# Two stages of a transformer layer: weight-scale sums split over VectorE and ScalarE, layer-norm statistics issued one tile ahead

## The edit

In the first reading of w1 and of w2 the odd chunks' sums of absolute values are done by ScalarE (an activation with Abs, whose sum over the row goes to accum_out, and whose element output goes to a scratch tile), and the even ones' by VectorE as before. Each load queue waits only for the engine that read its own buffer. In the first layer norm the statistics of tile i+1 are issued on VectorE ahead of the bias of tile i.

```diff
--- before.py
+++ after.py
@@ -253,23 +253,37 @@
                 nb = DH // width
                 nbatch = nchunk // nb
                 bw = nb * width
-                redv = []
+                redv = [0] * max(2, nbatch)
                 sv.wait(SY)
                 sv.wait(G)
+                ss.wait(SY)
+                ss.wait(G)
+                last_s = 0
                 for c in range(nbatch):
+                    sl = c % 2
+                    eng = SY if sl == 0 else G
                     if c >= 2:
-                        sv.wait(SY, redv[c - 2])
-                        sv.wait(G, redv[c - 2])
-                    eng = SY if c % 2 == 0 else G
-                    lv = dstg[c % 2].inc(eng.dma_start(
-                        stg[c % 2][:, 0:bw].rearrange("p (c n) -> p c n", n=width),
+                        if sl == 0:
+                            sv.wait(eng, redv[c - 2])
+                        else:
+                            ss.wait(eng, redv[c - 2])
+                    lv = dstg[sl].inc(eng.dma_start(
+                        stg[sl][:, 0:bw].rearrange("p (c n) -> p c n", n=width),
                         src_h[c * nb * 128:(c + 1) * nb * 128, :].rearrange(
                             "(c p) n -> p c n", p=128)), 16)
-                    dstg[c % 2].wait(V, lv)
-                    redv.append(sv.inc(V.tensor_reduce(
-                        nrm[:, c % 16:c % 16 + 1], stg[c % 2][:, 0:bw],
-                        axis=AX.X, op=OP.add, apply_absolute_value=True)))
+                    if sl == 0:
+                        dstg[sl].wait(V, lv)
+                        redv[c] = sv.inc(V.tensor_reduce(
+                            nrm[:, c % 16:c % 16 + 1], stg[sl][:, 0:bw],
+                            axis=AX.X, op=OP.add, apply_absolute_value=True))
+                    else:
+                        dstg[sl].wait(S, lv)
+                        ss.wait(S)
+                        redv[c] = last_s = ss.inc(S.activation(
+                            qh16[:, 0:bw], stg[sl][:, 0:bw], AF.Abs,
+                            accum_out=nrm[:, c % 16:c % 16 + 1]))
                 sv.wait(V)
+                ss.wait(V, last_s)
                 sv.inc(V.tensor_reduce(nrm[:, 20:21], nrm[:, 0:nbatch],
                                        axis=AX.X, op=OP.add))
                 sv.wait(TE)
@@ -368,9 +382,17 @@
                         xr[i][:], x_h[s, i * 128:(i + 1) * 128, :]), 16) for i in range(3)]
                     tcv = [0, 0]
                     lnuse = [0, 0]
+                    stats_v = {}
+
+                    def ln1_stats(i_):
+                        dxr[i_ % 3].wait(V, xload[i_])
+                        stats_v[i_] = ln_stats(xr[i_ % 3][:], (i_ % 4) * 4)
+
+                    ln1_stats(0)
                     for i in range(NT128):
-                        dxr[i % 3].wait(V, xload[i])
-                        r_ap, mb_ap, mbv_ = ln_chain(xr[i % 3][:], (i % 4) * 4)
+                        if i + 1 < NT128:
+                            ln1_stats(i + 1)
+                        r_ap, mb_ap, mbv_ = ln_fin((i % 4) * 4, stats_v[i])
                         sv.wait(S, mbv_)
                         if i >= 2:
                             st.wait(S, lnuse[i % 2])
```

## What the kernel has to compute

```python
x = x + layernorm(attn(layernorm(x), cos, sin, wq, bq, wk, wv, bv, wo, bo))   # x: 16 x 2048 x 1024
x = x + layernorm(ffn(layernorm(x), w1, conv_w, conv_b, w2))

def layernorm(x, eps=1e-5):
    return (x - mean(x, -1)) / sqrt(var(x, -1) + eps)
def weight_quant(w):                      # w1: 4096 x 1024, w2: 1024 x 4096, float32
    scale = 1.0 / clip(mean(abs(w)), 1e-5)
    return clip(round(w * scale), -1, 1) / scale
def ffn(x, w1, conv_w, conv_b, w2):
    h = act_quant(x) @ weight_quant(w1).T
    h = silu(depthwise_conv3(h) + conv_b)
    return act_quant(h) @ weight_quant(w2).T
```

## Baseline

| | before |
|---|---|
| time, median of 2 runs | 4697.21 us (4695.84 to 4698.58) |
| profiled execution's own time | 4694.42 us |
| its span, slowest core (core 6) | 4692.9 us |
| spans of the 8 cores | 4667.9 to 4692.9 us |
| TensorE matmul busy | 2826.3 us (60%) |
| VectorE busy | 2053.9 us (44%) |
| ScalarE busy | 1847.2 us (39%) |
| 120 to 190 us (first reading of w1) | VectorE 36.56 us busy, ScalarE 0.00, 240 GB/s |
| 430 to 510 us (first layer norm) | VectorE 37.17 us busy, ScalarE 15.86, TensorE 11.12, 105 GB/s |

### One profiled run, no edit

The page is one execution under the profiler, slowest core; times in us unless marked ns, Lnnn a source line. Parts: engine busy times, 40 slices in busy tenths (PEclk is TensorE's granted clock), DMA queues, the critical chain, the costliest instruction groups (busy, mean ns, idle before and its releaser), DMA issues. The chain is left out here.

```text
span 4692.9 us, 42067 instructions; the slowest of 8 cores (4667.9 to 4692.9 us)
## 1 busy us (share of the span) xinstructions
PE 2826.3 (60%) x12214; PEld 1056.7 (23%) x12366; DVE 2053.9 (44%) x3536; ACT 1847.2 (39%) x2155; POOL 51.7 (1%) x94
## 2 busy tenths in 40 slices
PE   0000387888882221778888852228885886376777
PEld 0000232222220111332222211113332332132333
DVE  1442443464645444344465654434443444334333
ACT  0113235887871221338787832112221221424232
POOL 0000000000000000000000000000000000100000
PEclk9999998999996665999898976659997997688888
DMA  7777100000001222000000002231111111433231
GB/s 202 248 263 237 60 28 7 3 3 5 3 5 43 68 69 74 34 21 1 5 3 5 3 14 71 73 135 41 50 50 54 50 50 38 158 103 97 99 117 68
DMA packets 154953, 311.69 MB, mean 66 GB/s; under 512 B 65445, under 2 KB 98277, under 8 KB 150630
## 3 DMA queue, kind: packets, MB, share of 16 engines
q1 hardware_dynamic: 139946, 235.54, 15.2%
q0 software_dynamic: 14784, 73.44, 4.7%
HBM read 206.16 MB, written 98.60 MB: 65 GB/s over the span
## 5 line engine op out<-in xcount | busy, mean ns | idle before, releaser
L693 ACT ACTIVATE ptil<-sc,negM 128x1024 bf16<-128x1024 f32 x1024 | 1043.9, 1148 | 209.2 <-PE sc L632 209.1
L706 PE MATMUL accB<-ptil,vres 128*65 128x512 bf16 x1024 | 398.6, 389 | 58.2 <-DVE tmpB L716 58.2
L629 PE MATMUL sc<-qres,kres 64*128 64x512 bf16 x1024 | 396.4, 388 | 52.8 <-ACT ptil L693 4.5
L702 PE MATMUL accA<-ptil,vres 128*65 128x512 bf16 x1024 | 425.5, 415 | 0.9 <-ACT ptil L693 0.8
L632 PE MATMUL sc<-qres,kres 64*128 64x512 bf16 x1024 | 407.7, 399 | 0.0
L1177 PE MATMUL p2a<-w2q,ring 128*128 128x512 bf16 x1004 | 237.8, 397 | 181.2 <-DVE outt L1194 154.6
L159 ACT ACTIVATE stat<-stat 128x1 f32<-128x1 f32 x128 | 25.9, 203 | 708.7 <-DVE stat L154 708.6
L1003 ACT ACTIVATE hsb<-pcA,convb_s 128x512 bf16<-128x512 f32 x128 | 88.0, 687 | 524.3 <-PE pcA L994 476.1
L866 PE MATMUL pw<-ident,xqtm 128*128 128x128 bf16 x256 | 32.4, 306 | 417.4 <-DVE xqtm L857 417.4
L970 PE MATMUL pwA<-xqd,w1q 128*128 128x512 bf16 x1004 | 242.7, 382 | 46.8 <-DVE hsc L979 45.3
L714 DVE COPY lbufB<-accB 1x512 f32<-1x512 f32 x64 | 43.8, 685 | 486.5 <-PE accB L706 483.6
(11 more groups left out here) (200 smaller groups left out, 4210.0 us busy)
## 6 DMA issues: line engine op xcount, KB each, us to landing
hs_sp<-hsb SPq DMA_DIRECT2D x64, 512.0 KB, 2.6
ring<-hs_sp SPq DMA_DIRECT2D x8, 4096.0 KB, 15.1
wstg<-w1t SPq DMA_DIRECT2D x8, 2048.0 KB, 11.3
wstg<-w1t POOLq DMA_DIRECT2D x8, 2048.0 KB, 13.7
wstg<-w2t SPq DMA_DIRECT2D x8, 2048.0 KB, 11.2
wstg<-w2t POOLq DMA_DIRECT2D x8, 2048.0 KB, 14.3
xra<-x SPq DMA_DIRECT2D x32, 512.0 KB, 3.3
xrb<-x SPq DMA_DIRECT2D x32, 512.0 KB, 4.2
```

What stands on the lines that cost most here:

```text
L629: TE.matmul(sc[sl][:, 0:512], kc_[0:64, kt * 128:(kt + 1) * 128], qc_[0:64, qc * 512:(qc + 1) * 512], start=True, stop=True, tile_position ...
L693: expv[pl] = ss.inc(S.activation(ptil[pl][:], sc[sl][:], AF.Exp, bias=negM[:, p:p + 1], scale=1.0))
L702: TE.matmul(accAd[:], dc4[:, kt, 0:65], ptil[pl][:, 0:512], start=(kt == 0), stop=(kt == NKT - 1))
L706: avv3[pl] = st.inc(TE.matmul(accB[:], dc4[:, kt, 65:130], ptil[pl][:, 512:1024], start=(kt == 0), stop=(kt == NKT - 1)))
```

## Expected

The prediction took the first readings of w1 and w2 as bound by loads; 11 to 22 us lost there against 15 us gained in the layer norm gave no change, 4697 + 2 = 4699 us, range 4682 to 4714 us.

## Timing with the edit

Run time stayed within half a per cent, down by 0.41%.

| | before | with the change |
|---|---|---|
| median time | 4699.39 us (38 runs) | 4683.33 us (39 runs) |
| ratio, 95% interval | 1 | 0.9959 [0.9941, 0.9977] |

The kernel became faster by 0.41%, 19 us of 4699 (interval 11 to 28 us); the two medians differ by 16 us. The change's 21 undisturbed runs have a median of 4679.6 us.

What follows compares the result with a forecast made beforehand.

Steps and rivals of the forecast that it cites:

- both loads start together and land together, and the queues stand idle during each pair of sums: First readings of w1 and w2: buffers split between two engines come free within a microsecond, losing 11 to 22 us.
- a lockstep: First readings of w1 and w2: a round of two chunks takes 15.1 + 4.4 = 19.5 us, queues idle during sums.
- the forecast's full lockstep: First readings: no stagger left between the two buffers' loads, 11 us lost for each weight, 22 us for both.
- the loads bound the first readings: First readings of w1 and w2: the loads set the time, not VectorE's sums of 4.4 us each.
- The layer norm's term: First layer norm: early statistics remove VectorE's 0.47 us wait for the square root, 15 us gained over 32 tiles.
- the 2.33 us wait would stay: Layer norm: VectorE still waits 2.33 us for ScalarE's tile and the transposes, as the statistics stand ahead of the bias.
- the forecast's lower end, 4682 us: Whole kernel: fast end of the range, with the stagger kept and only the layer norm's 15 us counting.
- a case that the forecast named and did not think the likeliest: First readings and layer norm: loads keep their stagger, only the layer norm's 15 us count, 4682 us; no separate chance given.

## Review

### Why the prediction was wrong

The forecast was no change, 4699 us, as the sum of 15 us gained in the first layer norm and 11 to 22 us lost in the weight stage. The kernel took 4683 us instead of 4699, a ratio of 0.9959 [0.9941, 0.9977]. The main cause of the gain is the layer norm: VectorE no longer waits 0.47 us a tile for ScalarE's square root, so a tile takes 5.97 us instead of 6.34. With the layer norm's change alone, the kernel took 11.9 us less than before (8 to 15, between the medians of the runs in which every core was granted a clock of 0.859 or more), and the stretch from the weights to the end of the second layer norm was 10.5 us shorter. With the split of the sums alone it took 7.9 us less by the same count (4 to 10), but that stretch was only 1.7 us shorter; with both, the stretch was 12.3 us shorter.

**The step that failed: "both loads start together and land together, and the queues stand idle during each pair of sums", 11 to 22 us lost.** It isn't there. With the change the first two chunks already land apart, and in the reading of w1 ScalarE's sums start 2.5, 4.9, 7.6 and 6.5 us behind VectorE's. The forecast took the stagger of the two buffers for the work of VectorE's serial sums alone, and took 15.1 us, the landing of the even chunk, for the landing of both. VectorE's rows before the change can't show that the odd chunk lands later, because VectorE was at the even one's sum until after that; the trace's record of the landings has them at 135.6 and 138.0 us on that core. On every core of every trace the odd chunk of a first pair lands 2.0 to 3.9 us behind the even one. With the buffers let go by two engines, the next loads are issued apart by about as much (2.2 us for w2; 4.1 for w1, where ScalarE also loads a table), and the distance grows from pair to pair, to 5.1 and 6.8 us. So, but for a short while behind the first pair, one load still runs while the other buffer is summed. The loads of w1, from the first issue to the last landing, took 60.1 us before and 59.9 with the change, those of w2 62.3 and 62.4.

The Trainium skill's page "DMA: Bandwidth & Descriptors" (section "Issuing engines are not separate DMA queues") says that transfers issued by different engines run on the same 16 DMA engines and interleave. The trace agrees as far as it goes: where both loads of a pair (4.2 MB together) were issued within a microsecond of each other, at about 142.6 us, they landed after 12.6 and 15.1 us (155.25 and 157.72), and not the first at half the time of the second, as it would be if one ran behind the other.

**That a lockstep would cost time was right, and it was priced too high.** When both loads of a pair were made to wait for both sums of the pair before, the first readings were 9.3 and 6.6 us longer than with the change, 15 us over the stretch up to the second layer norm's end; against the kernel before, they were 8.5 and 6.0 us longer, 14.5 together, where the forecast's full lockstep had 22. Part of the idle time was made up: for w1 no load was in flight for 11.3 us more than with the change, and the loads took 9.3 us longer.

**That the loads bound the first readings was right.** Four sums of 4.42 us for each weight went from VectorE to an engine that ran beside it, 35 us less work, and the two readings together became 1.4 us shorter, of 141.

**The layer norm's term, 32 x 0.47 = 15 us, was right in mechanism and some 3 to 4 us too high.** The wait of 0.47 us went, but 0.1 us came in its place between the statistics and the bias, so a tile gained 0.37 us. 32 such tiles make 11.8 us, and alone the change was worth 10.5 us in the trace and 11.9 in time. That the first tile of a sequence starts some 2 us later, because two tiles' statistics stand ahead of it, comes back at the last tile, which has none of a next one ahead of its bias: from the first to the last normalized tile of sequence 1 it is 7.3 us less (95.2 to 87.9), where 15 periods of 0.37 us less make 5.6.

**That the 2.33 us wait would stay was right, and for the reason given.** Over a sequence VectorE waited 37.2 us for the transposes before the change and 37.2 us with it. When the statistics were put behind the bias instead of ahead of it, that wait fell to 6.2 us, a tile took 3.94 us, and the stretch up to the second layer norm's end was 63.6 us shorter than with the change (the time's ratio to before was 0.9856 [0.98, 0.9912]). The Trainium skill's page "PSUM — Partial Sum Buffer" (section "Engine vs sequencer instructions") calls VectorE's queue a strict FIFO (first in, first out); the trace agrees: the bias that ran at 446.58 us had its square root from 442.3 us on, and still ran behind the statistics of the next tile, which began at 444.36 us. Ahead of the bias this work of 2.1 us delays it; behind it, all but 0.1 us of it disappears in the wait (5.97 to 3.94 us a tile).

That the measured time lies near the forecast's lower end, 4682 us, agrees with a case that the forecast named and did not think the likeliest, in which the two loads stay staggered and only the layer norm's gain counts; the layer norm's term was a few microseconds too high there, and the last microseconds are open.

What stays open: the traces show 12 of the timed 16 (medians) to 19 us. The interval of the time (11 to 28 us) holds 12, and by their ratios the two parts run alone (0.9965 [0.9928, 1.0001] and 0.9991 [0.9969, 1.0012]) are too uncertain to say whether the rest exists. The 7.9 us that the split of the sums gave alone would fill it, but no trace shows a stage of the weights that became shorter by as much. Why the load that GpSimd issues lands later than SyncE's was not tried either: it is also issued second, by 0.1 to 0.5 us in a first pair, and the two queues were never exchanged.

### What to carry to other kernels

Issuing the next tile's work early helps by what it hides, so look for the longest wait of the engine that runs the loop and put the early work into it: here the same five instructions, the next tile's statistics, were worth 0.37 us a tile ahead of the bias and 2.4 us behind it. Work that is taken from an engine whose stage is bound by loads hardly shortens that stage: 35 us less for VectorE, 1.4 us less for the two readings. And before two transfers are forecast to run in lockstep, look at when each one lands; a serial consumer hides the second landing, and then the stagger may belong to the transfers and not to the consumer.

### What the runs showed that was not expected

- Two loads of 2 MB, issued on SyncE's and GpSimd's queues some 0.5 us apart, landed 2.5 us apart (sums starting at 155.25 and 157.72, then at 173.92 and 176.39 us, where both loads of a pair were held back until both sums were done), SyncE's first each time. In the first pairs of all traces, issued 0.1 to 0.5 us apart, it was 2.0 to 3.9 us.
- ScalarE sums 128x4096 float32 absolute values in 3.62 + 0.19 us, where VectorE's reduction takes 4.42 us.
- When both loads of a pair were held back until both sums were done, the queues were idle for 13.0 us of w1's reading instead of 1.7, but its loads took only 9.3 us longer (means of the eight cores): about a fifth of the added idle time came back as faster loading.
- The distance between the two loads of a pair grew with no line of the code asking for it: for w2 it was 0.1 us at the first pair's issue and 2.2, 3.7 and 5.1 us at the next three.
